# Four blocks of the first two row tiles transposed by VectorE from a second staged copy

### What is the reference?

```python
def _laplacian(A):
    d = jnp.sum(A, axis=-1)
    dinv = 1.0 / jnp.sqrt(d)
    return A * dinv[:, None] * dinv[None, :]
...
def _L0_gnn_ref(x, A, theta, W, b, k):
    S = _laplacian(A)
    S = _poly(S, theta)          # I + t0*S + t1*S@S, t = sigmoid(theta)
    S = _laplacian(S)
    rank = jnp.argsort(jnp.argsort(-S, axis=-1), axis=-1)
    mask = jnp.where(rank < k, jnp.float32(1.0), jnp.float32(0.0))
    S = S * mask
    x = S @ x
    return x @ W.T + b
h = jnp.maximum(_layernorm(x, axis=-1), 0.0)
x = x + _L0_gnn_ref(h, adj, L0_gnn_theta, L0_gnn_W, L0_gnn_b, 4)
```

### What does the change do?

Columns of blocks 6 to 9 of row tiles 0 and 1 are no longer transposed by TensorE. Two further copies of the tiles (all 1280 main columns of both) are loaded in the staged layout, in eight transfers of 160 KB, into V and vec_bc, which now are one tensor; the transfers are issued behind stream tile 6. VectorE turns one block of both tiles at a time into head_LT, behind `head_low` of blocks 4 to 7, and ScalarE scales these blocks from head_LT, in place, instead of from PSUM. TensorE keeps blocks 4 and 5 in step 2 and blocks 10 and 11 in step 6. The broadcast into vec_bc waits for the last turn.

```diff
--- before.py
+++ after.py
@@ -63,6 +63,8 @@
     CHOSEN = [range(0, 2), range(2, 3)]
     SUMMED = {1: (), 2: (3,), 3: (4,), 4: (5, 6), 5: (7, 8), 6: (9, 10), 7: (11,)}
     RING = 3
+    SIDE = 6
+    MADE = 4
     XR = 6
     LATE = 7
     HEAD = 2
@@ -95,8 +97,8 @@
 
         prod = sb("prod", [P, XR, N])
         stream = [prod[:, i, :] for i in (4, 3, 5)]
-        V = sb("V", [P, N])
-        vec_bc = sb("vec_bc", [P, N])
+        V_and_vec = sb("V_and_vec", [P, 2, N])
+        V, vec_bc = V_and_vec[:, 0, :], V_and_vec[:, 1, :]
         y_out = sb("y_out", [P, NT, F])
         h = sb("h", [P, NT, F])
         ident = sb("ident", [P, P])
@@ -164,6 +166,7 @@
 
         stage_in = [sem(f"stage_in{i}") for i in range(2)]
         late_stage_in = sem("late_stage_in")
+        side_in, side_turned = sem("side_in"), sem("side_turned")
         mix_in = [sem(f"mix_in{i}") for i in range(2)]
         mix_turned = sem("mix_turned")
 
@@ -301,6 +304,13 @@
                         sp.dma_start(staged[0:LAST % G, LAST // G, :],
                                      adj[N - LAST % G:N, a * SPAN:(a + 1) * SPAN]).then_inc(signal, 16)
 
+            def load_side(m):
+
+                tile = adj[0:MAIN, :].rearrange("(b j k) n -> k j b n", b=GROUPS, j=G)[m]
+                for a in (0, 2, 1, 3):
+                    staged = V_and_vec[a * G:(a + 1) * G, m, 0:MAIN].rearrange("p (b c) -> p b c", b=GROUPS)
+                    sp.dma_start(staged, tile[:, :, a * SPAN:(a + 1) * SPAN]).then_inc(side_in, 16)
+
             def load_mix(m):
 
                 for t, a, i, count, col in MIX_RUNS:
@@ -361,10 +371,15 @@
                 if n == RING + 2:
                     load_inputs()
                 load_stream(n)
-            sp.wait_ge(T_made, NC + 1)
+                if n == RING + 1:
+                    sp.wait_ge(th_spread, 1)
+                    load_side(0)
+                    load_side(1)
+            sp.wait_ge(T_made, MADE)
             sp.wait_ge(stage_cleared, 2)
             load_stage(2, stage_in[0])
             store_vector(0)
+            sp.wait_ge(side_turned, MIX - SIDE)
             broadcast_vector(0)
             load_mix(2)
             load_stage(3, stage_in[1])
@@ -508,6 +523,9 @@
 
                 kr = lanes(k)
                 turned = T[0:kr, :, (k % 4) * P:(k % 4 + 1) * P]
+                if SIDE <= k < MIX:
+                    act.wait_ge(side_turned, k - SIDE + 1)
+                    turned = head_LT[:, k % 4, :, :]
                 if k == 1:
                     act.wait_ge(own_scaled, 1)
                 nc.scalar.activation(L_hi[0:kr, m0:high_to, k * P:(k + 1) * P], turned[:, m0:high_to, :],
@@ -532,8 +550,10 @@
             head_block(1, 0, 1)
             row_sum(2)
             for k in range(2, NB):
-                if k >= 4 and k % 4 == 0:
-                    act.wait_ge(T_made, k // 4 + 2)
+                if k == 4:
+                    act.wait_ge(T_made, 3)
+                if k == MIX:
+                    act.wait_ge(T_made, MADE)
                 for i in SUMMED.get(k, ()):
                     row_sum(i)
                 act.wait_ge(s_ready, k + 1)
@@ -753,6 +773,16 @@
                 else:
                     v.scalar_tensor_tensor(high, both, low_of_L[0:kr, k - MIX:k - MIX + 1], high.bitcast(f32),
                                            ALU.mult, ALU.add).then_inc(hd_Llo, 1)
+
+            SIDE_TURNS = {3: range(SIDE, 6), 4: (6,), 5: (7,), 6: (8,), 7: (9,)}
+
+            def turn_side(k):
+
+                dve.wait_ge(side_in, 16 * 2 * GROUPS)
+                dve.wait_ge(hd_Llo, max(k, 5))
+                v.transpose(head_LT[:, k % 4, :, :].rearrange("p m (b j) -> p m b j", b=GROUPS),
+                            V_and_vec[:, :, 0:MAIN].rearrange("p m (b i k) -> p m b k i", b=GROUPS, i=G)[:, :, :, k, :]
+                            ).then_inc(side_turned, 1)
 
             def publish_vector(n, col):
 
@@ -806,6 +836,8 @@
                     if i == summed[0] and k > 2:
                         low(i)
                 head_low(k, 0, 2)
+                for side in SIDE_TURNS.get(k, ()):
+                    turn_side(side)
                 for i in summed[1 if k > 2 else 0:]:
                     low(i)
 
@@ -1128,6 +1160,8 @@
             pe.wait_ge(hd_Lhi, 1)
             pe.wait_ge(own_high, 3)
             block_one()
+            PE_TURNS = {2: range(4, SIDE), 6: range(MIX, NB)}
+
             def head_step(k):
 
                 def one(stationary, moving):
@@ -1146,8 +1180,8 @@
                     pe.wait_ge(hd_scaled, k + 1)
                     if k == 6:
                         pe.wait_ge(head_again, HEAD)
-                    transpose_piece(0, BLK[k // 4 + 1], 0)
-                    transpose_piece(1, BLK[k // 4 + 1], 1).then_inc(T_made, 1)
+                    transpose_piece(0, PE_TURNS[k], 0)
+                    transpose_piece(1, PE_TURNS[k], 1).then_inc(T_made, 1)
                 pe.wait_ge(lo_ready, lo_count(k))
                 one(L_hi, A_lo)
```

### What does the profiler show before the change?

One profiled execution on the slowest core, in us unless ns is written; L12 is line 12 of the kernel. 1 busy time (PEld: TensorE's weight loads), 2 busy tenths in 40 slices (PEclk: granted clock), 3 DMA queues, 4 the chain that ended last, 5 costly groups with the idle time before them and its releaser, 6 DMA issues.

```text
span 236.8 us, 3458 instructions
## 1 busy us (share of the span) xinstructions
PE 231.4 (98%) x1205; PEld 198.4 (84%) x1205; DVE 191.8 (81%) x326; ACT 89.5 (38%) x190; POOL 67.8 (29%) x74
## 2 busy tenths in 40 slices
PE   6999999999999999999999999999999999999994
PEld 6888888878898889889889888988988988887993
DVE  3798989899935979959879979969987996969674
ACT  5487693765418026041536226222412622020000
POOL 3100003510023700000000572356075235635641
PEclk9999999999999999999999999999999999999999
DMA  6989805543992832999438303110000000000120
GB/s 229 387 316 311 200 5 176 137 91 119 360 330 64 242 125 86 280 271 309 88 118 191 80 19 81 10 25 23 16 18 11 17 0 22 22 6 17 22 70 16
DMA packets 23705, 29.06 MB, mean 123 GB/s; under 512 B 14509, under 2 KB 18916, under 8 KB 23692
## 3 DMA queue, kind: packets, MB, share of 16 engines
q1 hardware_dynamic: 22170, 27.11, 38.5%
q0 software_dynamic: 1520, 1.79, 3.0%
q10 hardware_dynamic: 2, 0.00, 0.0%
HBM read 28.18 MB, written 0.71 MB: 122 GB/s over the span
## 4 chain that ended last, share of the span: by engine, by line
PE 96%; DVE 1%; ACT 1%; issue 0%; ACTq 0%; DVEq 0%
PE U L1083 24%; PE U L1084 24%; PE U L1085 24%; PE U L1136 11%; PE U L1079 3%; PE U L1078 3%; PE U L1106 2%; PE T L1055 1%; PE U L1091 1%; PE U L1178 1%; ACT L485 1%; PE U L1070 1%; PE U L1066 1%; PE U L1062 1%; DVE y_out L936 0%
## 5 line engine op out<-in xcount | busy, mean ns | idle before, releaser
L1083 PE MATMUL U<-A_hi,L_lo 128*128 128x512 f32 (+5 forms) x296 | 104.6, 355 | 0.0
L1085 PE MATMUL U<-A_hi,L_hi 128*128 128x512 f32 (+5 forms) x296 | 104.5, 355 | 0.0
L1084 PE MATMUL U<-A_lo,L_hi 128*128 128x512 f32 (+5 forms) x296 | 104.5, 355 | 0.0
L1083 PEld LDWEIGHTS U<-A_hi,L_lo 128*128 128x128 f32 (+1 forms) x296 | 53.7, 181 | 8.6 <-DVE L_lo L851 0.4
L1084 PEld LDWEIGHTS U<-A_lo,L_hi 128*128 128x128 f32 (+1 forms) x296 | 53.6, 181 | 8.2
L1085 PEld LDWEIGHTS U<-A_hi,L_hi 128*128 128x128 f32 (+1 forms) x296 | 53.5, 181 | 8.3
L469 POOL DMA_INDIRECT scrap<-g_scratch,scrap x24 | 27.1, 1128 | 87.4 <-DVE scrap L957 78.9
L523 ACT ACTIVATE LT<-LT,s 128x128 f32<-128x128 f32 x80 | 24.3, 390 | 38.3 <-DVE LT L772 38.3
L469 POOL DMA_INDIRECT h<-g_scratch,scrap x20 | 23.5, 1176 | 12.3 <-DVE scrap L957 7.4
L874 DVE CUSTOM_DVE_ANT_0 prod<-prod,vec_bc 128x1354 f32<-128x1354 f32 (+1 forms) x15 | 24.9, 1658 | 2.4 <-DMA prod<-in_adj_dram 1.4
L565 ACT ACTIVATE L_hi<-LT 128x1536 fp32r<-128x1536 f32 x8 | 11.9, 1487 | 32.8 <-DVE LT L824 25.1
(11 more groups left out here) (176 smaller groups left out, 244.0 us busy)
## 6 DMA issues: line engine op xcount, KB each, us to landing
prod<-in_adj_dram SPq DMA_DIRECT2D x19, 677.0 KB, 4.9
row_stage<-in_adj_dram SPq DMA_DIRECT2D x32, 160.0 KB, 4.7
vec_bc<-vec_scratch SPq DMA_DIRECT2D x3, 677.0 KB, 3.6
V<-in_adj_dram SPq DMA_DIRECT2D x2, 677.0 KB
row_stage<-in_adj_dram SPq DMA_DIRECT2D x1, 677.0 KB, 6.4
prod<-in_adj_dram SPq DMA_DIRECT2D x2, 338.5 KB
row_stage<-in_adj_dram SPq DMA_DIRECT2D x32, 16.0 KB
row_stage<-in_adj_dram SPq DMA_DIRECT2D x1, 403.0 KB, 3.3
```

What stands on the lines that cost most here:

```text
L1083: mm.matmul(o, lo, A_hi[:, k, c0:c1], start=(k == 0), stop=False)
L1084: mm.matmul(o, hi, A_lo[:, k, c0:c1], start=False, stop=False)
L1085: return mm.matmul(o, hi, A_hi[:, k, c0:c1], start=False, stop=False)
```

### What were the times without the change?

| | before |
|---|---|
| median of 3 runs | 239.05 us (238.89 to 239.4) |
| the profiled execution | 238.57 us |
| its span | 236.8 us |
| TensorE busy | 231.4 us (98% of the span) |
| VectorE busy | 191.8 us (81%) |
| ScalarE busy | 89.5 us (38%) |
| chain that ended last, TensorE's share | 96% |
| read from HBM | 28.18 MB |

### What happened to the run time?

Slower: a run takes 2.4% more time than it did.

| | before | after |
|---|---|---|
| median time | 239.23 us (238.85 to 239.64, 6 runs) | 245.24 us (243.25 to 245.82, 6 runs) |
| ratio to before, 95% interval | | 1.0235 (1.0199 to 1.027) |
| the profiled execution | 238.57 us | 245.04 us |
| its span | 236.8 us | 243.3 us |
| TensorE busy | 231.4 us | 233.2 us |

The change makes the kernel 6 us slower.

What follows compares the result with a forecast made beforehand. TensorE was taken to bound the kernel; a tile 10 delay of 1.6 us, less 0.25 and 0.46 us, gave +0.9 us. Forecast 239.9 us, range 238.2 to 241.2.

Steps and rivals of the forecast that it cites:

- the saved transposes lie on a path that passes in full to the end: In the head, eight of TensorE's sixteen later transposes go, four per group: about 0.93 us off the path to the end.
- VectorE's four turns cost nothing: Four turns of 256 columns, estimated at 0.5 us each, stand well ahead of the blocks needing them; nothing was charged.
- The price of the copy, 3.5 to 4.6 us of the queue: 1.31 MB queued ahead of stream tiles 7 to 11: some 4.6 us at 271 GB/s, 3.5 us at a better rate.
- about 2 us of the copy fit into idle engines, so that tile 10 lands 1.6 us later: DMA idle time ahead of tile 10 takes up perhaps 2 us of the copy; tile 10 lands about 1.6 us later.
- only tile 10 matters: The copy's delay was counted only through tile 10, ScalarE's sum of it and then L_hi of block 6.
- the delay is passed on one for one: A delay d of tile 10 moves TensorE's start on block 6 from 31.22 to 30.97 + d.
- the forecast's own sum: The end moves by d - 0.25 - 0.46 us for a delay d of tile 10; with d = 1.6, +0.9 us.

### Why was the prediction wrong?

The direction (slower, by way of a late tile 10 and ScalarE's L_hi of block 6) was right; the size, 0.9 us forecast against 6.0 us measured, was not, and the time lay outside the range. The main cause of the measured outcome is the second copy: added by itself to the kernel before, with all transposes left on TensorE, it takes the time from 239.47 to 244.95 us.

- **That the saved transposes lie on a path that passes in full to the end.** The transposes did get shorter, 0.48 us per group. But with the copy left out and only the turns made, the kernel took 240.41 us against 239.47 us. TensorE's lead was eaten by waits that had not been there before: 0.4 us for ScalarE in the head and 1.1 us for VectorE behind it. A path on which the bottleneck engine shows no gap can still have next to no room beside it.
- **That VectorE's four turns cost nothing.** This step failed. Each took 0.65 us, not the 0.5 us estimated from a long turn, so 2.6 us in all, and VectorE works nearly without a pause from the middle of the head into row tile 2. With the turns made and no copy loaded, its L_lo of blocks 4 and following of row tile 2 began 1.3 us later (52.87 instead of 51.57 us), and TensorE waited 1.09 us for it. I looked only at whether a turn is ready for the block that reads it, and not at what stands behind it on VectorE. In the changed kernel as it is, this cost is hidden, as TensorE itself comes 6 us later.
- **The price of the copy, 3.5 to 4.6 us of the queue.** It was too low, and its lower end had no ground. At the 240 to 252 GB/s of the windows from 16 to 22 us, 1.31 MB are 5.2 to 5.5 us. The runs showed why: a transfer over 32 partitions moves slowly. With the same bytes, pieces and number of transfers spread over 128 partitions the window from 16 to 18 us moved 396 GB/s and the kernel took 241.23 us; with pieces four times as long on 32 partitions it stayed at 244 GB/s and 244.76 us. The Trainium skill, SBUF — State Buffer, section "Door 1: The DMA port swizzle", says that a span of 32 partitions reaches only 8 of SBUF's 16 DMA ports, with an asymptote of about 218 GB/s against 436 GB/s for 128 partitions. The traces agree in kind: 240 GB/s against 396 GB/s here, with the loads of x and others near the same windows. The 240 to 252 GB/s here lie above the page's 218 GB/s, and no run shows why. I had the row that showed this, 271 GB/s for a staged tile, and softened it.
- **That about 2 us of the copy fit into idle engines, so that tile 10 lands 1.6 us later.** This is the step that failed most. The idle share was partly the gap in which the queue had run empty and SyncE was waiting to issue tile 7, which it did at 15.74 us. With the copy in the queue this gap was filled, but all that was issued in it stood behind the copy: tiles 7 to 9 took 8.6 to 10.5 us to land instead of 3.9 to 4.7 us, and ScalarE's sum of tile 10 began 5.1 us later (34.15 instead of 29.07 us), not 1.6. With 5.1 us in its place the forecast's own sum gives 4.4 us, and the lower clock, below, adds 1.64 us. The shape of the copy decides here too: in two transfers over 128 partitions it moved 413 GB/s in the window from 16 to 18 us (some 3.2 us for 1.31 MB, an estimate), and the sum of tile 10 began only 1.0 us later than before, at 30.04 us.
- **That only tile 10 matters.** Tiles 7 and 8 came late as well, and TensorE waited 1.40 us ahead of block 5, before it waited 2.83 us ahead of block 6. This miss cost nothing that the trace shows: block 6 would have waited for tile 10 all the same, only longer.
- **That the delay is passed on one for one.** It grew. Having done nothing from 34 to 36 us, TensorE came back at a granted clock of 0.59 and 0.56 in the next two windows, and the two groups of block 6 ahead of the transposes took 1.64 us longer than before. With the copy spread over 128 partitions, in eight transfers or in two, TensorE's longest wait in the head was 0.9 us, the granted clock stayed at 1.00, and this loss was absent.

Two things stay open. TensorE was 0.78 us late already ahead of block 2. This arises between 6 and 10 us, where three matmuls at 7.46 us took 1.48 us (before: three at 7.27 us in 0.86 us) with the granted clock at 1.00 in either kernel. The delay is 0.66 to 1.08 us in four of the five kernels with a copy, absent in the fifth (long pieces on 32 partitions), and 0.02 and 0.22 us in the two without one; each figure is from one trace, and the kernel before scatters by 1.9 us between its own executions. Whether the copy has a part in it is not shown. And the 0.8 us between the copy over 128 partitions (241.2 us) and the turns without a copy (240.4 us) is not simply the later tiles: with two transfers the head ended 0.86 us later than with no copy, and the same 0.86 us stood already ahead of block 2.

### What carries over to other kernels?

Ask of a new transfer not only how many bytes it moves but over how many partitions it lands, and what was to be issued behind it: here every tile issued behind the copy landed later. Follow an engine that takes over work up to the next place where the bottleneck engine reads its results, not only to the result of the moved work. And where the bottleneck stands still for long, count a lower clock behind the stall too: 1.64 us here behind a wait of 2.83 us.

### What did the runs show of the hardware that was not expected?

- Loads over 32 partitions moved 218 to 262 GB/s in the windows from 16 to 22 us with the DMA engines taken up in full, with pieces of 1280 or of 5120 bytes alike; over 128 partitions the same pieces of 1280 bytes moved 396 GB/s.
- Behind the idle time from 34 to 36 us the six matmuls of a group took 2.46 instead of 1.38 us, at a granted clock of 0.59 on average. Behind the wait of 1.40 us ahead of block 5 a group took 1.49 us, and the granted clock stayed at 1.00; with the turns made and no copy, waits of 0.4 and 1.1 us left it at 1.00 as well.
- A turn of 256 columns took 0.65 us where one of 1280 columns takes 2.6 us: 2.5 against 2.0 ns for each column. Another turn of 256 columns in the same kernel, from columns that lie side by side, took 0.43 us.
